# Slots filled straight from PSUM, a buffer for rows fetched singly, and two more such tiles fetched by ScalarE

**Profile.** One profiled execution on the slowest core, in us unless ns is written; L12 is line 12 of the kernel. 1 busy time (PEld: TensorE's weight loads), 2 busy tenths in 40 slices (PEclk: granted clock), 3 DMA queues, 4 the chain that ended last, 5 costly groups with the idle time before them and its releaser, 6 DMA issues.

```text
span 543.9 us, 8600 instructions
## 1 busy us (share of the span) xinstructions
PE 440.8 (81%) x2326; PEld 235.2 (43%) x2326; DVE 143.6 (26%) x228; ACT 159.2 (29%) x265; POOL 389.8 (72%) x413
## 2 busy tenths in 40 slices
PE   2858889586886969799596988989497898959978
PEld 0214444253533435354253534444253443526767
DVE  3002333132231323214032231323232132311412
ACT  1403343222231231324133232233233232332322
POOL 5777777777777777777777777777777777777710
PEclk9999999799898979989798997999899899997998
DMA  8632323233332323333232332324333232333300
GB/s 254 146 61 26 29 26 30 26 29 27 28 27 27 29 26 28 29 28 26 27 28 28 28 28 26 29 28 27 28 28 27 27 28 27 28 28 26 26 10 2
DMA packets 18759, 19.58 MB, mean 36 GB/s; under 512 B 9041, under 2 KB 10068, under 8 KB 18698
## 3 DMA queue, kind: packets, MB, share of 16 engines
q0 software_dynamic: 13088, 13.43, 29.8%
q1 hardware_dynamic: 5200, 5.25, 3.2%
q10 hardware_dynamic: 422, 0.35, 0.3%
HBM read 18.99 MB, written 0.01 MB: 35 GB/s over the span
## 4 chain that ended last, share of the span: by engine, by line
POOL 56%; issue 19%; PE 15%; DMA 6%; SPq 1%; ACT 1%; DVE 1%; POOLq 0%; DVEq 0%
POOL emb L234 56%; DMA w1p_sb<-ow_pairs_dram 5%; PE l_ps L622 5%; PE gram_ps L601 2%; PE tr_ps L650 2%; PE l_ps L690 1%; PE gram_ps L690 1%; DMA emb<-table_dram,rows 1%; PE tr_ps L574 1%; PE l_ps L628 1%; PE gram_ps L669 0%; PE l_ps L615 0%; SPq L199 0%; ACT feat L406 0%; SPq L200 0%
## 5 line engine op out<-in xcount | busy, mean ns | idle before, releaser
L234 POOL DMA_INDIRECT emb<-table_dram,rows x409 | 389.6, 953 | 128.5 <-issue 123.8
L622 PE MATMUL l_ps<-w_sb,feat 128*128 128x512 f32 x390 | 201.4, 666 | 6.8 <-ACT feat L406 3.9
L622 PEld LDWEIGHTS l_ps<-w_sb,feat 128*128 128x128 f32 x390 | 80.0, 215 | 110.4 <-issue 87.2
L574 PE MATMUL tr_ps<-ident_sb,emb 128*128 128x128 f32 x208 | 37.4, 302 | 53.9 <-DMA emb<-table_dram,rows 52.8
L308 DVE COPY gram_c<-gram_ps 32x432 f32<-32x432 f32 x60 | 36.5, 609 | 139.7 <-PE gram_ps L601 139.3
L413 ACT COPY slots<-feat 64x512 f32<-64x512 f32 (+3 forms) x66 | 58.6, 888 | 34.8 <-DVE feat L277 32.7
L601 PEld LDWEIGHTS gram_ps<-slots 64*128 64x128 f32 x960 | 56.1, 188 | 26.8 <-issue 15.5
L425 ACT COPY gram_c<-gram_ps 32x432 f32<-32x432 f32 x60 | 30.5, 508 | 123.1 <-PE gram_ps L601 122.8
L601 PE MATMUL gram_ps<-slots 64*128 64x108 f32 x960 | 61.2, 277 | 6.7 <-DVE gram_c L308 6.7
L277 DVE COPY feat<-tr_ps 128x512 f32<-128x512 f32 (+1 forms) x32 | 15.7, 492 | 179.6 <-PE tr_ps L574 179.6
L574 PEld LDWEIGHTS tr_ps<-ident_sb,emb 128*128 128x128 f32 x208 | 25.7, 151 | 80.0 <-issue 78.5
(11 more groups left out here) (70 smaller groups left out, 177.2 us busy)
## 6 DMA issues: line engine op xcount, KB each, us to landing
emb<-table_dram SPq DMA_DIRECT2D x896, 0.2 KB
emb<-table_dram,rows POOLq DMA_INDIRECT x409, 3.3
w_sb<-ow_dram SPq DMA_DIRECT2D x3, 1024.0 KB, 10.2
w1p_sb<-ow_pairs_dram SPq DMA_DIRECT2D x1, 708.0 KB
w_sb<-ow_dram SPq DMA_DIRECT2D x1, 512.0 KB, 22.3
w_sb<-ow_dram SPq DMA_DIRECT2D x1, 256.0 KB, 13.5
idx_raw<-idx_dram ACTq DMA_DIRECT2D x1, 208.0 KB, 2.7
w1d_sb<-ow_dram SPq DMA_DIRECT2D x1, 128.0 KB
```

Of the source, the lines that this page charges most:

```text
L234: pool.indirect_dma_start(out=emb[:, t % RING, c // 2, c % 2 * D:(c % 2 + 1) * D], out_offset=None, in_=table, in_offset=bass.IndirectOffs ...
L574: last = nc.tensor.transpose(tr_ps[:, n % 2, (k - a) * P:(k - a + 1) * P], emb[:, t % RING, k, :], ident_sb[:])
L622: nc.tensor.matmul(l1_ps[t % 2][:], feat[t % 2][:, n - 1, :], w1_sb[:, n - 1, :], start=False, stop=False)
```

**Timings so far.**

| what | value |
|---|---|
| time, median of 3 runs | 546.7 us (545.34 to 548.03) |
| profiled execution, its own time | 545.66 us |
| its span | 543.9 us |
| TensorE matmul busy (PE) | 440.8 us, 81% |
| GpSimd busy (POOL) | 389.8 us, 72% |
| ScalarE busy (ACT) | 159.2 us, 29% |
| VectorE busy (DVE) | 143.6 us, 26% |
| mean granted TensorE clock | 0.939 |
| chain that ended last | POOL 56%, issue 19%, PE 15%, DMA 6% |

**Task.**

```python
h = relu(dense @ dw1 + db1)
dense_emb = relu(h @ dw2 + db2)                          # (2048, 64)
sparse_emb = emb_tables[f_ids, sparse_idx]               # (2048, 26, 64)
emb = concatenate([dense_emb[:, None, :], sparse_emb], axis=1)
inter = einsum('bfd,bgd->bfg', emb, emb)                 # 27 x 27 per sample
pairs = inter[:, iu0, iu1]                               # 351 above the diagonal
z = concatenate([emb.reshape(B, -1), pairs], axis=1)
z = relu(z @ ow1 + ob1); z = relu(z @ ow2 + ob2); z = relu(z @ ow3 + ob3)   # 512, 256, 128
return z @ ow4 + ob4
```

**Modification.** Each engine now fills `slots`, both halves, from the PSUM bank that it has just copied to `feat`: four copies for each group, where there were two for each of two parts (8 and 5 pairs) from `feat`. TensorE's waits for a bank are on the slot copies. Rows fetched singly land in `row_pair`, one place for each such tile, together with the other column of that pair, so SyncE no longer waits for the ring. Tiles 7 and 14 join the tiles whose last column comes row by row; ScalarE issues those in portions of 12, two in each tile from tile 1. In tile 15 the `result(3)` of ScalarE comes behind the slot copies of group 2, where it stood ahead of them.

```diff
 GROUPS = [(0, 4), (4, 8), (8, 12), (12, 13)]
-ROW_TILES = [2, 4, 6, 8, 10, 12, 15]
-ROWS_AT_ONCE = 32
+SP_TILES = [2, 4, 6, 8, 10, 12, 15]
+ACT_TILES = [7, 14]
+ROW_TILES = SP_TILES + ACT_TILES
+SP_ROWS = 32
+ACT_ROWS = 12
 BATCHES = [(0, 4), (4, 8), (8, 12), (12, 14), (14, 15), (15, 16)]
 LAST = BATCHES[-1][0]
-SLOT_PARTS = [(0, 8), (8, 13)]
-LAST_PARTS = [(0, 8), (8, 12), (12, 13)]
...
+        row_pair = sb("row_pair", [P, len(ROW_TILES), 2 * D])
...
+        def row_numbers(engine, first, count):
+
+            i, p = divmod(first, P)
+            return nc.values_load_multi_w_load_instructions(
+                row_of[0:1, i, p:p + count], engines=[engine], min_val=0, max_val=NF * V - 1,
+                skip_runtime_bounds_check_because="DVE clamps every row number")[1]
...
             sp.wait_ge(row_step, 3)
-            for i, t in enumerate(ROW_TILES):
-                if t >= RING:
-                    sp.wait_ge(transposed, (t - RING + 1) * NG)
-                for p in range(0, P, ROWS_AT_ONCE):
-                    _, r = nc.values_load_multi_w_load_instructions(
-                        row_of[0:1, i, p:p + ROWS_AT_ONCE], engines=[mybir.EngineType.SP], min_val=0,
-                        max_val=NF * V - 1, skip_runtime_bounds_check_because="DVE clamps every row number")
-                    for k in range(ROWS_AT_ONCE):
-                        sp.dma_start(emb[p + k:p + k + 1, t % RING, NP - 1, D:2 * D],
+            for i in range(len(SP_TILES)):
+                for p in range(0, P, SP_ROWS):
+                    r = row_numbers(mybir.EngineType.SP, i * P + p, SP_ROWS)
+                    for k in range(SP_ROWS):
+                        sp.dma_start(row_pair[p + k:p + k + 1, i, D:2 * D],
                                      table[bass.ds(r[k], 1), :]).then_inc(row_gathered[i], 16)
...
                 for n, (a, b) in enumerate(GROUPS):
-                    for c in range(2 * a, 2 * b - (b == NP and t in ROW_TILES)):
+                    by_row = n == NG - 1 and t in ROW_TILES
+                    for c in range(2 * a, 2 * b - by_row):
+                        home = row_pair[:, ROW_TILES.index(t)] if by_row else emb[:, t % RING, c // 2]
                         pool.indirect_dma_start(
-                            out=emb[:, t % RING, c // 2, c % 2 * D:(c % 2 + 1) * D], out_offset=None, in_=table,
+                            out=home[:, c % 2 * D:(c % 2 + 1) * D], out_offset=None, in_=table,
...
-            def odd_slots(t, a, b):
-                dve.wait_ge(feat_act, 2 * t + (1 if b <= 8 else 2))
-                dve.wait_ge(feat_dve, 2 * t + (1 if b <= 12 else 2))
-                for h in range(2):
-                    src = feat[t % 2][D:P, a:b].rearrange("p k (c h j) -> p h j c k", h=2, j=HALF)[:, h]
-                    last = nc.vector.tensor_copy(slots[t % 2][h * D:(h + 1) * D, :, :, NP + a:NP + b], src)
+            def group_slots(t, n):
+                a, b = GROUPS[n]
+                for half, base in ((0, a), (1, NP + a)):
+                    src = tr_ps[half * D:(half + 1) * D, n % 2, 0:(b - a) * P].rearrange(
+                        "p (k c h j) -> p h j c k", k=b - a, h=2, j=HALF)
+                    for h in range(2):
+                        last = nc.vector.tensor_copy(slots[t % 2][h * D:(h + 1) * D, :, :, base:base + b - a], src[:, h])
                 last.then_inc(slots_dve, 1)
...
                 evac_features(t, 1)
+                group_slots(t, 1)
                 if t >= 1:
                     hidden1_turn(t - 1)
-                odd_slots(t, *SLOT_PARTS[0])
                 if mid_stage(t) and mid_stage(t)[1] == 1:
                     hidden2(mid_stage(t)[0])
                 evac_features(t, 3)
-                odd_slots(t, *SLOT_PARTS[1])
+                group_slots(t, 3)
             gram_copies(14, 0)
             gram_copies(14, 1)
             turn_gram(14)
             hidden2(3)
             pairs_copy(14)
             evac_features(15, 1)
+            group_slots(15, 1)
             hidden1_turn(14)
-            odd_slots(15, *LAST_PARTS[0])
-            odd_slots(15, *LAST_PARTS[1])
             evac_features(15, 3)
-            odd_slots(15, *LAST_PARTS[2])
+            group_slots(15, 3)
...
             act.dma_start(idx_raw[:], idx).then_inc(idx_in, 16)
-            act.dma_start(row_raw[:], row_idx).then_inc(row_idx_in, 16)
             act.dma_start(bias_sb[:], biases).then_inc(dense_w_in, 16)
             act.dma_start(dense_sb[:], dense_t).then_inc(dense_w_in, 16)
             act.dma_start(dw1_sb[:], dw1).then_inc(dense_w_in, 16)
             act.dma_start(dw2_sb[:], dw2).then_inc(dense_w_in, 16)
+            act.dma_start(row_raw[:], row_idx).then_inc(row_idx_in, 16)
             act.wait_ge(dense_w_in, 4 * 16)
...
-            def even_slots(t, a, b):
-                act.wait_ge(feat_act, 2 * t + (1 if b <= 8 else 2))
-                act.wait_ge(feat_dve, 2 * t + (1 if b <= 12 else 2))
-                for h in range(2):
-                    src = feat[t % 2][0:D, a:b].rearrange("p k (c h j) -> p h j c k", h=2, j=HALF)[:, h]
-                    last = nc.scalar.copy(slots[t % 2][h * D:(h + 1) * D, :, :, a:b], src)
+            def group_slots(t, n):
+                a, b = GROUPS[n]
+                for half, base in ((0, a), (1, NP + a)):
+                    src = tr_ps[half * D:(half + 1) * D, n % 2, 0:(b - a) * P].rearrange(
+                        "p (k c h j) -> p h j c k", k=b - a, h=2, j=HALF)
+                    for h in range(2):
+                        last = nc.scalar.copy(slots[t % 2][h * D:(h + 1) * D, :, :, base:base + b - a], src[:, h])
                 last.then_inc(slots_act, 1)
...
+            def rows_part(part):
+
+                if part == 0:
+                    act.wait_ge(row_step, 3)
+                per_tile = -(-P // ACT_ROWS)
+                if part < per_tile * len(ACT_TILES):
+                    i, p = len(SP_TILES) + part // per_tile, part % per_tile * ACT_ROWS
+                    r = row_numbers(mybir.EngineType.Activation, i * P + p, min(ACT_ROWS, P - p))
+                    for k in range(len(r)):
+                        act.dma_start(row_pair[p + k:p + k + 1, i, D:2 * D],
+                                      table[bass.ds(r[k], 1), :]).then_inc(row_gathered[i], 16)
...
                 evac_features(t, 0)
+                group_slots(t, 0)
                 if t >= 1:
                     pick_pairs(t - 1)
                     hidden1(t - 1)
                 dense_slots(t)
-                even_slots(t, *SLOT_PARTS[0])
+                if t >= 1:
+                    rows_part(2 * t - 2)
                 if mid_stage(t):
                     upper_act(*mid_stage(t))
                 evac_features(t, 2)
-                even_slots(t, *SLOT_PARTS[1])
+                group_slots(t, 2)
+                if t >= 1:
+                    rows_part(2 * t - 1)
             gram_copies(14, 0)
             hidden2(3)
             gram_copies(14, 1)
             evac_features(15, 0)
+            group_slots(15, 0)
             pick_pairs(14)
             hidden1(14)
             dense_slots(15)
-            even_slots(15, *LAST_PARTS[0])
             hidden3(3)
             evac_features(15, 2)
+            group_slots(15, 2)
             result(3)
-            even_slots(15, *LAST_PARTS[1])
-            even_slots(15, *LAST_PARTS[2])
             pick_low_pairs()
...
                 a, b = GROUPS[n]
                 if 2 * t + n // 2 > 0:
-                    pe.wait_ge((feat_act, feat_dve)[n % 2], 2 * t + n // 2)
+                    pe.wait_ge((slots_act, slots_dve)[n % 2], 2 * t + n // 2)
...
-                by_row = [u for u in ROW_TILES if u % RING == t % RING and u <= t and b == NP]
-                pe.wait_ge(gathered[t % RING][n], (t // RING + 1) * 32 * (b - a) - 16 * len(by_row))
-                if t in by_row:
+                fewer = [u for u in ROW_TILES if u % RING == t % RING and u <= t and n == NG - 1]
+                pe.wait_ge(gathered[t % RING][n], (t // RING + 1) * 32 * (b - a) - 16 * len(fewer))
+                if t in fewer:
                     pe.wait_ge(row_gathered[ROW_TILES.index(t)], 16 * P)
                 for k in range(a, b):
-                    last = nc.tensor.transpose(tr_ps[:, n % 2, (k - a) * P:(k - a + 1) * P], emb[:, t % RING, k, :],
-                                               ident_sb[:])
+                    home = row_pair[:, ROW_TILES.index(t), :] if t in fewer else emb[:, t % RING, k, :]
+                    last = nc.tensor.transpose(tr_ps[:, n % 2, (k - a) * P:(k - a + 1) * P], home, ident_sb[:])
                 last.then_inc(transposed, 1)
 
             def turn_pairs(t, evacuated):
-                pe.wait_ge(feat_act, evacuated)
+                pe.wait_ge(slots_act, evacuated)
                 if t == LAST:
                     pe.wait_ge(last_picked, 2)
                 else:
...
```

(10 more changed lines are left out.)

**Forecast.** The prediction took GpSimd to bound the kernel up to the last tile; -2.5 us for two gathers less and +0.6 us in tile 15 gave -1.9 us, so 544.8 us, range 542.5 to 548.5.

**Outcome.** Change in run time: -1.2%.

| | before | after |
|---|---|---|
| median of the runs | 546.59 us (544.97 to 548.12, 10 runs) | 540.05 us (539.51 to 541.26, 9 runs) |
| ratio | 1 | 0.9882 (95% interval 0.9865 to 0.9898) |
| span of the profiled execution | 543.9 us | 536.9 us |
| gathers of GpSimd | 409 | 407 |
| start of the last gather | 517.63 us | 512.06 us |

A forecast was written before the change was run, and what follows sets the result against it.

The forecast's parts named there:

- GpSimd bounds the kernel, and a gather costs 1.25 us, so that two gathers less save 2.5 us: GpSimd up to the last tile: one gather less in tile 7 and one in tile 14, 2 x 1.25 = 2.5 us earlier.
- The last wait for gathers that sets the end is that of tile 14's single pair: Tile 14's single-pair group: its transpose at 489.58 us comes 2.5 us earlier; TensorE then works almost without pause.
- The slot copies are off the path in the middle tiles, so their new source is worth nothing there: Middle tiles: slot copies are off the path, as TensorE has the slack of its 52.8 us; no term in the sum.
- In the last tile four slot copies of ScalarE now stand ahead of the result of the batch before: Tile 15: four copies, up to 2.5 us, delay the last group's transpose by up to 1.1 us; 0.6 us taken.
- The rival: if ScalarE's row fetches share one generator with SyncE's: Tile 12's rows: SyncE pushed back up to 123 us, time about 640 us, or some 560; chance of slower 0.15.

**Why the prediction was wrong.**

The main cause of the gain that was missed: VectorE's slot copies from SBUF to SBUF had slowed GpSimd's gathers, which bound the kernel, and copies from PSUM don't. 22 gathers of the kernel before lasted longer than the usual 0.94 us, by 3.3 us in all, every one beside such a copy; the kernel after has none past its first 12 us, and took 540.05 us against 546.59. With VectorE's source put back to SBUF alone, 18 long gathers came back, with 1.8 us; with ScalarE's put back alone, none; with the change made but for the two further tiles fetched row by row, they were gone too.

The forecast's steps:

- **GpSimd bounds the kernel, and a gather costs 1.25 us, so that two gathers less save 2.5 us.** Right. Without the two further tiles GpSimd's last gather started 2.71 us later, 0.20 us of it from the first 12 us, and the kernel took 542.55 us against 540.05.
- **The last wait for gathers that sets the end is that of tile 14's single pair.** Right for the kernel before, not for the one after. That transpose came 6.06 us earlier (489.58 to 483.52 us), and TensorE then waited 0.83 us for gathers of tile 15, so the end came to hang on GpSimd's last gathers.
- **The slot copies are off the path in the middle tiles, so their new source is worth nothing there.** This step failed: the sum had no term for it, and it was worth 3.3 us. The copies' own time was off the path, and VectorE was busy a quarter of the span; but a gather that met such a copy from SBUF could last up to 0.28 us longer, and GpSimd had no slack to take that up. The forecast took 1.25 us as GpSimd's own pace, though the profile of the kernel before held the excess: 389.6 us busy in 409 gathers is a mean of 953 ns, while most gathers in the timeline are 0.94 us. The difference, over all gathers, is some 4 us (the 24 long records give 3.7), and gathers of 1.10 and 1.11 us stood in the timeline right beside VectorE's copies.
- **In the last tile four slot copies of ScalarE now stand ahead of the result of the batch before, and the transpose that needs its bank loses 0.6 us.** The mechanism was right, the size was not: the transpose waited 0.15 us, by the line of its weight load. The price of a copy was taken from one that reads SBUF, 0.62 us for 64x256; from PSUM it took 0.40 us. With ScalarE's copies put back to SBUF the wait was 1.21 us by the same line, near the 1.1 us that the forecast set as the most.
- **The rival: if ScalarE's row fetches share one generator with SyncE's, SyncE falls behind and the kernel gets far slower.** It didn't show. SyncE's rows ran at 0.48 us each after as before (80.18 us for 166, 79.75 us for 165), and a portion of 12 rows took ScalarE 5.04 us, within its idle time:

```profile
191.47 5.04 ACTq L485 DMA_DIRECT2D row_pair<-table_dram  x12
197.80 0.59 ACT L413 COPY feat<-tr_ps 128x512 f32<-128x512 f32 x1 [6.34 <-PE tr_ps L598]
```

So the sum should have been -2.5 - 3.3 + 0.15 = -5.7 us in place of -1.9 us. The last gather of GpSimd did start 5.57 us earlier (517.63 to 512.06 us), and the medians fell by 6.5 us, with an interval of 5.6 to 7.4. Timed and traced a second time, the kernel after was at a ratio of 0.9897 (0.9869 to 0.9925), about 5.6 us, and its last gather started at 512.98 us: its first 12 us had held the gathers up by 1.45 us, where it was 0.50 us in the first trace. The rest of the 6.5 us, 0.9 us or less, is within what the runs scatter and isn't explained. The traces differ by 7.0 us, but 1.4 us of that lie behind the last gather, where the execution of the kernel after was granted a clock of 1.00 for 6 us and that of the kernel before a mean of 0.74; the second trace of the kernel after shows 0.50 there.

In the Trainium skill, the page SBUF — State Buffer, section Who interferes with whom, says that VectorE and GpSimd share a pair of SBUF ports, that a copy of VectorE in a mode with two ports locks GpSimd out of it, and that ScalarE has no part in that pair and never waits on anyone. The traces agree on who is involved: 22 long gathers in the kernel before and 18 with VectorE's source put back, none with ScalarE's put back. The page VectorE: DVE Perf Modes, section Mode 2×_2P, says that this mode needs SBUF, as PSUM has one read port for VectorE, so that a source in PSUM excludes it; that agrees with the zero long gathers beside the copies from PSUM. No run here shows the port or the mode itself. The first page also says that the one that comes second waits for the whole instruction of the first. The records of the kernel before agree where a copy comes first: of 55 gathers beside a copy, 18 began while one was running that had over 0.12 us to go, all 18 were long, and each ended 0.80 to 0.83 us after that copy did. Of the other 37, four were long; they ended 0.12 us after a copy that had begun 0.44 to 0.50 us into them. The 22 were longer by 0.04 to 0.28 us each. Where the gather came first, copies waited in turn: eight copies of 64x320 that began 0.52 to 0.64 us into a gather all ended 1.09 us after its start, and took up to 0.57 us, where 0.45 us is the mean. So what a gather lost hung on when it met the copy: it is a matter of how the two fell in time, and the 3.3 us are no fixed price.

**What to carry to other kernels.**

Where GpSimd's gathers bound a kernel, read the records of single gathers, not the mean pace, and look what VectorE does beside each long one: an f32 copy from SBUF to SBUF on VectorE cost up to 0.28 us of gather in the kernel before, and the same work with its source in PSUM nothing, though VectorE's own time was longer (0.43 us against 0.40 us for 64x256). Not every instruction of VectorE in SBUF does so: none of the 35 gathers beside its transposes from SBUF to SBUF in the kernel before was long. An engine that is idle for three quarters of the span can still slow the one that isn't. When an order of work is priced, take the duration from a copy with the same source: ScalarE's 64x256 copy took 0.63 us from SBUF and 0.40 us from PSUM.

**What had not been expected of the hardware.**

ScalarE copied the same 64x256 elements, with the same strides, in 398 ns from PSUM and in 632 ns from SBUF; VectorE showed the opposite order, 425 ns and 401 ns. The gathers of the first 12 us were held up too, beside VectorE's arithmetic on the row numbers in SBUF, by 0.50 us in one execution and 1.45 us in another of the same kernel. And TensorE's granted clock in the 6 us after its pause in the last tile's products was 1.00 (2.4 GHz) in one execution, after 2.31 us, and 0.50 (1.2 GHz) in another of the same kernel, after 2.57 us; from there to the end the two took 13.0 and 15.5 us.
